# Attention scores from two fp32r parts a head, two heads in the two row halves of the array

**Profiler page.** How to read it: one execution, slowest core, us unless ns; L and a number is a source line. 1 busy time by engine, 2 the same in 40 slices (tenths; PEclk the granted TensorE clock), 3 DMA queues, 4 the chain that set the end, 5 groups by cost and what they waited for, 6 DMA issues and landing times.

```text
span 303.6 us, 5277 instructions
## 1 busy us (share of the span) xinstructions
PE 257.4 (85%) x1742; PEld 148.1 (49%) x1744; DVE 208.9 (69%) x334; ACT 173.8 (57%) x254; POOL 109.0 (36%) x188
## 2 busy tenths in 40 slices
PE   2999999979889999997998969997978894398561
PEld 2888888857544434442443433444232583265110
DVE  3557999957887667663575754764497407989993
ACT  5459999400076566662565654656369902657752
POOL 1000002230443444333244440443164394467971
PEclk9999999999999999996899997999799998979655
DMA  6772000486167666685377558847415822000122
GB/s 206 207 229 86 0 1 1 55 143 116 16 93 104 89 91 96 104 117 73 56 107 103 79 86 117 198 82 116 157 26 158 298 63 101 0 0 36 62 80 103
DMA packets 18769, 29.26 MB, mean 96 GB/s; under 512 B 4416, under 2 KB 4928, under 8 KB 18752
## 3 DMA queue, kind: packets, MB, share of 16 engines
q1 hardware_dynamic: 18752, 29.05, 47.8%
HBM read 11.80 MB, written 2.23 MB: 46 GB/s over the span
## 4 chain that ended last, share of the span: by engine, by line
PE 49%; SPq 18%; DVE 12%; DMA 10%; issue 4%; ACT 4%; POOL 1%; DVEq 0%; POOLq 0%
PE slot L369 15%; PE pv L444 8%; PE slot L429 7%; SPq L264 6%; PE slot L410 6%; SPq L252 5%; PE pv L369 5%; SPq L251 4%; DMA qr<-negrows 4%; PE mt L369 3%; PE slot L412 2%; DMA kr<-slots_k 2%; DVE negmax L751 2%; DVE z L889 2%; PE slot L513 2%
## 5 line engine op out<-in xcount | busy, mean ns | idle before, releaser
L751 DVE TENSOR_REDUCE negmax<-slot 128x2 f32<-128x1024 f32 (+2 forms) x96 | 97.9, 1045 | 52.5 <-PE slot L412 52.3
L591 ACT ACTIVATE probs<-slot 128x1024 f32<-128x1024 f32 (+1 forms) x96 | 83.9, 884 | 60.3 <-PE slot L429 60.1
L987 POOL TENSOR_SCALAR_AFFINE_SELECT probs<-probs 128x512 f32<-128x512 f32 x64 | 42.0, 658 | 90.3 <-ACT probs L591 90.2
L410 PE MATMUL slot<-kr,qr 96*128 96x512 bf16 (+3 forms) x256 | 61.5, 307 | 4.4 <-DMA kr<-slots_k 3.2
L429 PE MATMUL slot<-qr,kr 99*128 99x512 bf16 (+3 forms) x256 | 52.5, 309 | 8.6 <-DMA qr<-negrows 6.6
L444 PE MATMUL pv<-probs,v_ring 128*32 128x128 f32 (+3 forms) x512 | 49.9, 467 | 2.2 <-ACT pv_sb L613 1.6
L412 PE MATMUL slot<-mask,ident 128*128 128x128 bf16 x256 | 49.4, 222 | 0.0
L429 PEld LDWEIGHTS slot<-qr,kr 99*128 99x128 bf16 x256 | 16.8, 97 | 48.0 <-DVE negmax L751 23.7
L410 PEld LDWEIGHTS slot<-kr,qr 96*128 96x128 bf16 x256 | 25.4, 99 | 22.0 <-issue 6.9
L412 PEld LDWEIGHTS slot<-mask,ident 128*128 128x128 bf16 x256 | 25.6, 100 | 4.4 <-issue 1.1
L369 PE MATMUL slot<-x_hi,w_hi 128*128 128x512 f32 x48 | 19.6, 409 | 5.6 <-DVE x_lo L700 5.6
(11 more groups left out here) (134 smaller groups left out, 418.4 us busy)
## 6 DMA issues: line engine op xcount, KB each, us to landing
qr<-slots_q SPq DMA_DIRECT2D x32, 192.0 KB, 5.1
kr<-slots_k SPq DMA_DIRECT2D x32, 192.0 KB, 5.5
raw<-in_xT SPq DMA_DIRECT2D x8, 256.0 KB, 3.5
outsum<-pv_sb SPq DMA_DIRECT2D x32, 64.0 KB, 3.7
outsum<-recips SPq DMA_DIRECT2D x8, 256.0 KB
xb<-in_x SPq DMA_DIRECT2D x1, 2048.0 KB, 10.1
out<-res SPq DMA_DIRECT2D x8, 256.0 KB, 2.0
raw<-in_WqT SPq DMA_DIRECT2D x4, 256.0 KB, 3.0
```

Of the source, the lines that this page charges most:

```text
L410: nc.tensor.matmul(o[:, 0:width], qr[r][0:RB, hh, b * L + i * P:b * L + (i + 1) * P], kr[r][0:RB, hh, b * L:b * L + width], start=True, st ...
L591: nc.scalar.activation(o, a, ACT.Exp).then_inc(exp_done, 1)
L751: nc.vector.tensor_reduce(negmax[r % 2][:, s0:s0 + ns, i], a, AX.X, ALU.max, negate=True).then_inc(max_done, 1)
L987: nc.gpsimd.affine_select(out=v, in_=v, compare_op=ALU.is_ge, fill=0.0, base=0, pattern=[[0, S4], [1, P]], channel_multiplier=-1).then_inc ...
```

**Timings so far.**

| | before |
|---|---|
| median of three runs | 304.79 us (302.81 to 306.6) |
| span of the profiled execution | 303.6 us |
| busy: TensorE, its weight loads, VectorE, ScalarE, GpSimd | 257.4, 148.1, 208.9, 173.8, 109.0 us |
| TensorE busy from 90 to 110 us, clock granted, DMA share | 18.86 of 20 us, 1.00, 0.65 |
| the same from 130 to 150 us | 17.93 of 20 us, 0.83, 0.62 |
| chain that ended last | TensorE 49%, SyncE's queue 18%, VectorE 12%, DMA 10% |
| staging DMAs, 192 KB each, issue to landing | queries 5.1 us, keys 5.5 us |

**Reference program.**

```
q, k, v = (x @ W.T + b) split into 32 heads of 16          # x: 2 x 512 x 512
scores  = q @ k.T / sqrt(16); causal mask; softmax; @ v
x1 = layernorm(x + attn @ Wo.T + bo)
x2 = layernorm(x1 + int8_layer(x1))                         # int8 weights, a scale per token
```

**Change tried.** Queries and keys are split into two fp32r parts in place of three bf16 parts, so that a head takes 48 rows of fp32 instead of 96 rows of bf16. The two heads of a pair lie at rows 0 and 64 of the ring, and their score matmuls use the two 64-row halves of the array and write two PSUM banks. The mask remains a bf16 matmul over the whole array for each block. The factor 1/sqrt(16) moves from the evacuation to the exponential. The split is one VectorE instruction a block where it was four, and one ScalarE instruction where it was two. The three rows of maxima go out in two DMAs, one for a head. A ring is now set to 1.0 whole before it is used, and one ring lies where a buffer of the split was, so that staging can begin earlier.

```diff
-NB = 6
+NB = 3
 RB = NB * HD
 RM = 3
+HALF = P // GH
...
-    return [(3, 0, 2, 512), (3, 2, 2, 512), (2, 0, 2, 384), (2, 2, 2, 384), (1, 0, 4, 256), (0, 0, 4, 128)][u]
+    return [(3, (0,), 512), (3, (1,), 512), (2, (0,), 384), (2, (1,), 384), (1, (0, 1), 256), (0, (0, 1), 128)][u]
...
-        slots_q = at("slots_q", [P, KC, NB, T], BF16, 0)
-        slots_k = at("slots_k", [P, KC, NB, T], BF16, 48 * KB)
+        slots_q = at("slots_q", [P, KC, NB, T], F32R, 0)
+        slots_k = at("slots_k", [P, KC, NB, T], F32R, 48 * KB)
...
-        ring_at = (128, 136, 184, 112)
-        qr = [at(f"qr{r}", [P, GH, T], BF16, ring_at[r] * KB) for r in range(4)]
-        kr = [at(f"kr{r}", [P, GH, T], BF16, (ring_at[r] + 4) * KB) for r in range(4)]
+        ring_at = (184, 128, 136, 112)
+        qr = [at(f"qr{r}", [P, T], F32R, ring_at[r] * KB) for r in range(4)]
+        kr = [at(f"kr{r}", [P, T], F32R, (ring_at[r] + 4) * KB) for r in range(4)]
...
                 for hh in range(GH):
-                    p0 = (GH * r + hh) * HD
-                    sp.dma_start(qr[r][0:RB, hh, :], slots_q[p0:p0 + HD, m, :, :]).then_inc(staged[r], 16)
-                    sp.dma_start(kr[r][0:RB, hh, :], slots_k[p0:p0 + HD, m, :, :]).then_inc(staged[r], 16)
+                    p0, to = (GH * r + hh) * HD, HALF * hh
+                    sp.dma_start(qr[r][to:to + RB, :].bitcast(F32),
+                                 slots_q[p0:p0 + HD, m, :, :].bitcast(F32)).then_inc(staged[r], 16)
+                    sp.dma_start(kr[r][to:to + RB, :].bitcast(F32),
+                                 slots_k[p0:p0 + HD, m, :, :].bitcast(F32)).then_inc(staged[r], 16)
...
-                sp.dma_start(qr[r][RB:RB + RM, :, :], negrows[:, :]).then_inc(rows_set[r], 16)
+                for hh in range(GH):
+                    of = slice(hh * RM * B * KC, (hh + 1) * RM * B * KC)
+                    sp.dma_start(qr[r][HALF * hh + RB:HALF * hh + RB + RM, :].bitcast(F32),
+                                 negrows[of, :].bitcast(F32)).then_inc(rows_set[r], 16)
...
                 dst = slot[(2 * u) % 3]
-                for n in range(ns):
-                    s = s0 + n
-                    hh, b = s // B, s % B
-                    o = dst[:, n, :] if ns == 2 else dst[:, n * width // 512, (n * width) % 512:(n * width) % 512 + width]
-                    nc.tensor.matmul(o[:, 0:width], qr[r][0:RB, hh, b * L + i * P:b * L + (i + 1) * P],
-                                     kr[r][0:RB, hh, b * L:b * L + width], start=True, stop=False)
-                    mm = nc.tensor.matmul(o[:, width - P:width], ident[:, :], mask[:, :], start=False, stop=True)
+                for n, b in enumerate(bs):
+                    for hh in range(GH):
+                        rows_of = slice(HALF * hh, HALF * hh + RB)
+                        nc.tensor.matmul(dst[:, hh, n * width:(n + 1) * width],
+                                         qr[r][rows_of, b * L + i * P:b * L + (i + 1) * P],
+                                         kr[r][rows_of, b * L:b * L + width], start=(n == 0), stop=False,
+                                         skip_group_check=True)
+                for n, b in enumerate(bs):
+                    for hh in range(GH):
+                        mm = nc.tensor.matmul(dst[:, hh, (n + 1) * width - P:(n + 1) * width], ident[:, :], mask[:, :],
+                                              start=False, stop=True, skip_group_check=True)
                 mm.then_inc(s_ready, 1)
...
-                for c in range(ns):
-                    s = s0 + c
-                    hh, b = s // B, s % B
-                    o = dst[:, c, 0:width] if ns == 2 else dst[:, c * width // 512, (c * width) % 512:(c * width) % 512 + width]
-                    mm = nc.tensor.matmul(o, kr[r][0:RB + RM, hh, b * L + j * P:b * L + (j + 1) * P],
-                                          qr[r][0:RB + RM, hh, b * L + j * P:(b + 1) * L], start=True, stop=True)
+                for c, b in enumerate(bs):
+                    for hh in range(GH):
+                        rows_of = slice(HALF * hh, HALF * hh + RB + RM)
+                        mm = nc.tensor.matmul(dst[:, hh, c * width:(c + 1) * width],
+                                              kr[r][rows_of, b * L + j * P:b * L + (j + 1) * P],
+                                              qr[r][rows_of, b * L + j * P:(b + 1) * L], start=True, stop=True)
                 mm.then_inc(t_ready, 1)
...
                     nc.scalar.activation(slots[:, t, h, (blk % 2) * L:(blk % 2 + 1) * L],
-                                         src.unsqueeze(1).broadcast_to([P, 3, L]), ACT.Identity,
-                                         bias=bias[:, t:t + 1], scale=scale).then_inc(part_hi, 1)
-                    nc.scalar.activation(full[n % 4][:, :], src, ACT.Identity,
-                                         bias=bias[:, t:t + 1], scale=scale).then_inc(full_ready, 1)
+                                         src.unsqueeze(1).broadcast_to([P, 2, L]), ACT.Identity,
+                                         bias=bias[:, t:t + 1]).then_inc(part_hi, 1)
...
-                    dve.wait_ge(full_ready, n + 1)
-                    nc.vector.tensor_tensor(f, f, slots[:, t, h[0], c], ALU.subtract).then_inc(part_rest, 1)
-                    dve.wait_ge(part_rest, n + 1)
-                    nc.vector.tensor_copy(slots[:, t, m[0], c], f).then_inc(part_mid, 1)
-                    dve.wait_ge(part_mid, n + 1)
-                    nc.vector.tensor_tensor(slots[:, t, l[0], c], f, slots[:, t, m[0], c],
-                                            ALU.subtract).then_inc(parts_done, 1)
-                    nc.vector.tensor_copy(slots[:, t, m[1], c], slots[:, t, m[0], c]).then_inc(copies_done, 1)
+                    dve.wait_ge(part_hi, n + 1)
+                    nc.vector.scalar_tensor_tensor(out=slots[:, t, l, c], in0=banks[4 * (blk % 2) + t],
+                                                   scalar=bias[:, t:t + 1], in1=slots[:, t, h, c].bitcast(F32),
+                                                   op0=ALU.add, op1=ALU.subtract).then_inc(parts_done, 1)
```

More of the change, by code:

```diff
@@ L63 @@
 KB = 1024
-Q_HI, Q_MID, Q_LO = (3, 4, 5), (1, 2), (0,)
-K_HI, K_MID, K_LO = (0, 2, 4), (1, 3), (5,)
+Q_HI, Q_LO = slice(0, 2), 2
+K_HI, K_LO = slice(0, 3, 2), 1
 def unit(u):
-    return [(3, 0, 2, 512), (3, 2, 2, 512), (2, 0, 2, 384), (2, 2, 2, 384), (1, 0, 4, 256), (0, 0, 4, 128)][u]
+    return [(3, (0,), 512), (3, (1,), 512), (2, (0,), 384), (2, (1,), 384), (1, (0, 1), 256), (0, (0, 1), 128)][u]
 def build(nc, xT, x, WqT, bq, WkT, bk, WvT, bv, WoT, bo, WfT, ws, fb, out):
@@ L98, in build @@
         raw = [at(f"raw{i}", [P, 512], F32, (176 + 2 * i) * KB) for i in range(4)]
-        full = [at(f"full{i}", [P, L], F32, (184 + 2 * i) * KB) for i in range(4)]
-        bias_q, bias_qs, bias_k = [at(f"bias{i}", [P, KC], F32, 192 * KB + 32 * i) for i in range(3)]
+        bias_q, bias_k = [at(f"bias{i}", [P, KC], F32, 192 * KB + 32 * i) for i in range(2)]
         bv_all = at("bv_all", [P, D], F32, 202 * KB)
-        ring_at = (128, 136, 184, 112)
-        qr = [at(f"qr{r}", [P, GH, T], BF16, ring_at[r] * KB) for r in range(4)]
-        kr = [at(f"kr{r}", [P, GH, T], BF16, (ring_at[r] + 4) * KB) for r in range(4)]
+        ring_at = (184, 128, 136, 112)
+        qr = [at(f"qr{r}", [P, T], F32R, ring_at[r] * KB) for r in range(4)]
+        kr = [at(f"kr{r}", [P, T], F32R, (ring_at[r] + 4) * KB) for r in range(4)]
         probs = [at(f"probs{r}", [P, S4 * 1280], F32, (144 + 20 * r) * KB) for r in range(2)]
@@ L122, in build @@
         wo_raw = [at(f"wo_raw{k}", [P, D], F32, (48 + 12 * (k // 2) + 8 + 2 * (k % 2)) * KB) for k in range(KC)]
-        wo_lo = at("wo_lo", [P, KC, D], F32R, 128 * KB)
-        wo_hi = at("wo_hi", [P, KC, D], F32R, 136 * KB)
+        wo_lo = at("wo_lo", [P, KC, D], F32R, 184 * KB)
+        wo_hi = at("wo_hi", [P, KC, D], F32R, 128 * KB)
         wf = at("wf", [P, KC, D], BF16, (72 + 8) * KB)
@@ L149, in build @@
         negrest = sb("negrest", [P, S4 * KC], F32)
-        negparts = [sb(f"negparts{i}", [P, RM, S4 * KC], BF16) for i in range(2)]
-        negrows = sb("negrows", [RM * S4 * KC, P], BF16)
+        negparts = [sb(f"negparts{i}", [P, GH, RM, B * KC], BF16) for i in range(2)]
+        negrows = at("negrows", [RM * S4 * KC, P], F32R, 201 * KB)
         consts = sb("consts", [P, 3], F32)
@@ L168, in build @@
         consts_done, bias_done = sem("consts_done"), sem("bias_done")
-        proj_done, full_ready = sem("proj_done"), sem("full_ready")
-        part_hi, part_rest, part_mid, parts_done = sem("part_hi"), sem("part_rest"), sem("part_mid"), sem("parts_done")
-        copies_done, v_done = sem("copies_done"), sem("v_done")
+        proj_done, part_hi, parts_done, v_done = sem("proj_done"), sem("part_hi"), sem("parts_done"), sem("v_done")
         staged = [sem(f"staged{r}") for r in range(4)]
@@ L291, in _ @@
             sp.wait_ge(parts_done, 13)
```

(107 more changed lines are left out.)

**Effect.** The kernel now needs 2.6% more time.

The changed kernel is slower: 1.026 of the time before, 95% interval 1.019 to 1.033, or about 8 us on 305.7 us; whether it is slower by more than 2% stays open. The profiled execution spans 310.0 us against 303.6.

The account below looks back on a forecast made before the run. TensorE's body alternating with SyncE's queue was taken to bound the head loop. Saving 1.4 us in two steps, 10 us over some 14, plus about 1 us before the loop gave 304.8 - 11 = 294; predicted 295 us, range 282 to 313.

Parts of the forecast that it names:

- two steps cost TensorE's work of one step (its body) plus one pass of the queue: Head loop: TensorE's 9.0 us body and SyncE's queue, 10.4 us, alternate on the path, so two steps cost 19.4 us.
- the queue's pass gets 1 us shorter: Head loop, SyncE's queue: staging 48 rows of 4 KB for 96 of 2 KB takes about 1 us off 10.4 us.
- the body gains some 0.4 us: TensorE's work in a head-loop step: paired score matmuls save time, mask switches cost some, leaving a gain of some 0.4 us.
- both of its terms: TensorE's body: 16 score pairs a step take 3.1 us against 4.5; masks between half-array matmuls add perhaps 1 us of switches.
- the strongest way to the other side: Score matmuls: fp32r loads run serially, 6.1 us a step against 4.5, plus switches, queue unchanged: about 316 us; slower by over 2%: 0.24.
- about 1 us is won before the loop: Before the head loop: the single VectorE pass for the parts gives about 1 us.
- the sum: Whole kernel: 10 us over some 14 steps and about 1 us before the loop, 304.8 - 11 = 294 us.

**Why the prediction was wrong.**

The main cause of the slower time is the second row DMA of each step. Added to the kernel before by itself, it cost 4.4 of the 8 us (ratio 1.0145). SyncE's queue does everything in order: in the kernel before it issued seven DMAs in an ordinary step, a pass of 8.5 to 9.0 us in steps of 9.0 to 9.9 us, and the eighth added 0.78 us to a queue that had hardly any slack. The rows of maxima then came later, and the waits of TensorE for its first transposed scores rose from 17.0 us to 21.3 us in all. The second cause is TensorE's clock: with two heads in the two halves of the array it fell to its lower level from 84 to 98 us, and two steps became 3.2 us longer. TensorE's shorter work in a step gave back 1.7 us: with the row DMAs of the loop left out of both kernels, the changed one was that much ahead behind the low stretch (111.1 against 112.7 us). The three add up to 5.9 us; the rest of the 8 us is not attributed. With no row DMAs in the loop the two kernels took 297.5 and 296.4 us. The kernel was to come out at 295 us and measured about 313.

Point by point:

- **That two steps cost TensorE's work of one step (its body) plus one pass of the queue.** Right for the kernel before. It did not carry over: in the changed kernel the chain runs through three passes in a row, from 124.0 to 154.0 us, without a body between them, so that a step there costs a whole pass (9.4 us from the start of one to the next, 11.7 us where two more DMAs are in it), and the queue's share of the chain is up from 18% to 26%.
- **That the queue's pass gets 1 us shorter, one more row DMA included, since rows of 4 KB replace rows of 2 KB.** This is the step that failed. From the first staging to the last rows an ordinary pass took 9.2 to 9.6 us, where it had taken 8.5 to 9.0 us (9.9 us once, held up by a wait). The four staging issues took 4.18 us a step against 4.23, and landing took 5.4 and 5.3 us against 5.1 and 5.5: fewer and larger rows of the same bytes gave nothing. The row DMA was counted as if it were covered; its 0.78 us stood almost in full. The Trainium skill, page "DMA: Bandwidth & Descriptors", section "Rules for kernel authors", advises against splitting a transfer into two for disjoint partition halves. The trace agrees with the advice, by the queue's time: each half took 0.78 us to issue where the whole took 0.80.
- **That the body gains some 0.4 us.** Nearly right, 8.33 to 8.04 us at full clock, but by luck, as both of its terms were off. In the quickest steps the sixteen pairs took 4.1 us, where 3.1 had been estimated (the kernel before: 4.5), and the masks took 1.5 us against 1.3, so 0.2 us more and not 1. The lines below show where the rest of the halved streams went, first in the kernel before, then in the changed one (start us, us, engine, line, what; 410 and 411 are the scores, 412 and 417 the mask, 429 and 434 the transposed scores):

```profile
99.67 0.39 PE L410 MATMUL slot<-kr,qr 96*128 96x512 bf16 x1 [0.38 <-DMA kr<-slots_k]
99.89 0.22 PE L412 MATMUL slot<-mask,ident 128*128 128x128 bf16 x1
99.95 0.38 PE L410 MATMUL slot<-kr,qr 96*128 96x512 bf16 x1
100.17 0.22 PE L412 MATMUL slot<-mask,ident 128*128 128x128 bf16 x1
100.23 0.59 PE L429 MATMUL slot<-qr,kr 99*128 99x512 bf16 x2
```

```profile
123.82 0.45 PE L411 MATMUL slot<-kr,qr 48*128 48x512 f32 x2
124.19 0.11 PEld L417 LDWEIGHTS slot<-mask,ident 128*128 128x128 bf16 x2 [0.24 <-issue]
124.20 0.29 PE L417 MATMUL slot<-mask,ident 128*128 128x128 bf16 x2
124.41 0.51 PE L434 MATMUL slot<-qr,kr 51*128 51x512 f32 x2
124.75 0.42 PE L411 MATMUL slot<-kr,qr 48*128 48x512 f32 x2
```

  Before, a mask follows its score matmul after 0.22 us, its weights loaded 0.01 us after that matmul began, and the unit of two scores and two masks takes 0.56 us (99.67 to 100.23). In the halves two matmuls go at once, but the weights of the whole-array mask are loaded, and the mask starts, only 0.38 us after the pair, and the next half-array load waits for the mask in turn: 0.59 us (123.82 to 124.41). The transposed scores, followed by another pair and not by a mask, gain most: 0.34 us for two of 512 columns against 0.43. The narrowest unit, four scores of 128 columns and their masks, loses: 0.70 us against 0.56. The Trainium skill, page "TensorEngine Tiling (Array Packing)", section "Key Properties", says that a change of the tiling mode drains the engine. The trace agrees: 0.38 us from pair to mask, where 0.22 us was enough before. No run separates the switch from the slower fp32r loads; a mask in the same halves was not tried.
- **That the strongest way to the other side is fp32r loads that go one after another, for 316 us.** They did not: the two loads of a pair overlap, with 24.7 us busy for 256 loads of 201 ns. That 316 us is near the measured 313 is chance.
- **That about 1 us is won before the loop.** The first score came 0.8 us earlier (65.85 against 66.65 us), but step 2 began where it had (82.28 against 82.13).
- **The clock was not in the sum at all.** Before it fell at 84.5 us, TensorE had made its half-array pairs and waited 0.88 us for the first rows of maxima; in the kernel before a wait of 1.02 us there passed at full clock, with twice the streams of scores. With the score pairs of the first three steps made twice, the fall at 84 us was gone, but so was most of that wait (0.21 us was left), and the time did not improve (319.4 us). Without row DMAs the kernel before stayed at 1.00 throughout the loop, and the changed kernel still ran from 84 to 98 us at 0.57. The Trainium skill, page "TensorE: Matmul & The Clock Gate", Part 1, says that the clock is throttled by default and that activity releases it; the trace agrees for this stretch, where more work and less waiting kept the clock up. The later low stretches are not explained by these runs.

**What to carry to other kernels.**

Before adding a DMA to a step, add up the issue times of the queue that it joins and set them beside the step: a queue whose pass takes 8.5 to 9.0 us of steps of 9.0 to 9.9 us has no room for 0.8 us more, however few bytes it moves. Packing two small matmuls into halves of the array paid little here, where a whole-array matmul stood between most pairs (8.33 to 8.04 us a step), and it pays only as far as TensorE is what ends the step; here some steps waited for staging even without row DMAs. The packed kernel also lost the clock where the other held it, so a matmul that gets shorter should be read together with the granted clock of its stretch.

**What the runs showed of the hardware.**

- Two fp32r matmuls with 48 rows each, in the two row halves and on two PSUM banks, start within 3 ns of each other and take 0.45 us as a pair of 512 columns, by the profile's modelled ends; their loads overlap too (201 ns each).
- A staging DMA of 192 KB within SBUF landed 5.1 and 5.5 us after its issue with rows of 2 KB, and 5.4 and 5.3 us with rows of 4 KB (medians for queries and keys): the row size made no difference here.
- Issuing a row DMA took 0.78 us of SyncE's queue for 24 rows, and 0.80 us for 48; issued from ScalarE it took 0.73 us of ScalarE's own order.
- With two heads in the halves of the array the clock fell where the kernel before held it: at 83.7 to 86.0 us in each of the three profiled executions with the pairs as the change has them, for 13.7 us each time, and in none of the three of the kernel before and its variants, which first fell at 139.4 and 143.1 us, or not in the loop at all.
